# Four attention and FFN pairs on one core: the deep layers' mask put into PSUM by ScalarE, their layer loop written out, and 128-row scores in the first attention

## The chip, the cores and the metric

The kernel runs on 1 core of a Trainium2 chip. The metric is the device time of one execution in microseconds; the time of a version is the median of several runs. The engines are named as in the profile: PE (TensorE: matmuls and transposes), PEld (its weight loads), DVE (VectorE), ACT (ScalarE), POOL (GpSimd) and SP (it issues the DMAs).

## What is computed

`x` is 4 sequences of 512 tokens with 128 features, `ctx` 4 contexts of 77 tokens. Four blocks follow one another, each `x = x + xattn(layernorm(x), ctx)` and then `x = x + ffn(layernorm(x))`. The change touches the first attention and the last FFN.

```python
# L0: cross-attention, 16 heads of 8 features, scores clipped at 10000
attn = jnp.einsum('bhqd,bhkd->bhqk', q, k) * D ** (-0.5)
attn = jax.nn.softmax(jnp.clip(attn, -CLAMP, CLAMP), axis=-1)
x = jnp.einsum('bhqk,bhkd->bqhd', attn, v).reshape(B, Nq, Cq) @ Wo + bo

# L3's "FFN": 6 layers of local attention and a gated FFN
mask = (it < jb) | (it > jb + w) | (jb == -1)          # windows of w = 32 tokens
sim = jnp.einsum('bhwie,bhwje->bhwij', bq, bk2) * QK_SCALE   # 16 heads of 64
attn = jax.nn.softmax(jnp.where(mask, -jnp.finfo(sim.dtype).max, sim), -1)
out = jnp.einsum('bhwij,bhwje->bhwie', attn, bv2)
...
for i in range(DEPTH):                                  # DEPTH = 6
    x = attn_layer(shift_tokens(x), Wqkv[i], q_scale[i], k_scale[i], Wo[i]) + x
    x = ffn_layer(shift_tokens(x), ln_g[i], ln_b[i], W1[i], b1[i], W2[i], b2[i]) + x
```

## The kernel before

Every engine has its own program; semaphores order them. Each stage's work is a list of slots, written by hand, which all engines walk in the same order: an engine carries out the slots of the list that are its own. `x` stays in SBUF, features on partitions.

**First attention (L0).** A unit is one of 32 groups: a sequence's 512 queries in two halves, times four groups of four heads. `kbd_` holds the keys as block-diagonal columns: for a head, only its 8 rows are not zero. The scores of a unit (slot "s", L366) are two matmuls, one for each 128 queries, of 4 x 77 columns; a float32 matmul is two passes, so a unit has four rows L366. Since the four heads of a group lie in one half of the 128 rows, the matmul takes only those 64 rows. Behind the scores come DVE's maximum and subtraction, a clip on POOL (L562), the exponential, sums, POOL's normalisation (L565), transposes (L380) and the product with the values (L389). The layernorm and the projection (L357) of the next sequence go between.

**Deep stream (`stream`).** A tile is 128 tokens; 6 layers of 16 tiles are 96 tiles. `slots` lists one turn; a slot ("sim", -2, 0) means: the scores' first half of the tile two before this turn's. So a turn works on several tiles at once. The kinds that the text speaks of, in PE's program unless another engine is named:
- qk 0 to 3 (L989): the four products of a tile with its query and key weights, 128x512 each, into two banks by turns. sq (ACT, L1128) squares each, n2 (DVE, L1182) sums it, uw (DVE, L1207 and L1211) multiplies it by rotary tables; ad and mul (POOL) finish it, and tr 0 to 3 (L996) transposes it.
- sim 0 and 1 (L1029): the scores, 64 matmul rows each with 64x32 weights, into the two banks `ps[4]` and `ps[5]` (together `pair`). They accumulate onto a mask that two matmuls with the identity (L1015, bf16) have put there. max (DVE, L1216) takes the row maxima of both banks, sub subtracts, exp (ACT, L1143) opens the next turn.
- pt, pv (L1039, L1052): transposes of the probabilities, product with the values, into the same two banks; out (DVE, L1233) scales it into SBUF and raises `lot`; ot (L1063) transposes that, wo (L1073) projects it into `ps[7]`.
- tr, v, pt and ot use two banks in turn (a ring); ACT evacuates each (L1156) and raises `ring_ev`.
- FFN, once in four tiles: fin (L235) and fback (L241), the layernorm's transposes; fg 0 to 2, each a gate product into `ps[6]` (L1091, gelu on ACT at L1171) and a value product into `ps[7]` (L1095); fstt (DVE, L1254) multiplies both and raises `fh`; fdown (L1103) is the last product.

Two waits in `stream_pe` matter: the mask's matmuls wait for `lot` of the tile before, and wo waits for `fh` of every fg ahead of it in the list, since both use `ps[7]`:

```python
pe.wait_ge(s["lblk"], SLACK + T)
pe.wait_ge(s["fh"], SLACK + L * 3 * NB + wo_at[J])
```

The first 12 turns are written out, then a loop on every engine runs five times over 16 turns (80 turns), with waits and weight addresses computed in registers, and the last turns are written out again:

```python
turns(0, range(-1, FULL))
with eng.Fori(0, DEPTH - 1) as L:
    turns(L, range(FULL, FULL + TL))
turns(0, range(FULL + (DEPTH - 1) * TL, DEPTH * TL + 11))
```

Of the kernel before, what the change touches and what calls it, by code (L numbers as in the profile page):

```python
# [50 lines left out]
def program(nc, A, out, x_dram, cw_dram):  # L51
    ctx = ExitStack()
    with ctx:
# [255 lines left out]
        def xscores(n):  # L309
            return xpair[n % 2][:, :].rearrange("p (a c) -> p a c", a=2)[:, :, 0:4 * KV]  # L310
# [10 lines left out]
        def xattn_pe(pe, i, stage):  # L321
# [25 lines left out]
            for kind, u, k in xwork(i):  # L347
# [11 lines left out]
                elif kind == "s":  # L359
                    pe.wait_ge(s["cen"], SLACK + U - 1)  # L360
                    pe.wait_ge(s["xr_ev"], SLACK + xring[(i, "q", b if clamp else u, 0)] + 1)
                    if clamp:
                        lo, q = 64 * (j % 4 // 2), j % 4
                        for a in range(2):
                            t = 2 * (j // 4) + a
                            mm = pe.matmul(xscores(u)[:, a, :], qx[lo:lo + 64, b % 2, t * TT:(t + 1) * TT],  # L366
                                           kbd_[n][lo:lo + 64, b, q * 4 * KV:(q + 1) * 4 * KV], start=True, stop=True)
                    else:
                        for t in range(NT):
                            mm = pe.matmul(xscores(u)[:, t // 2, t % 2 * 2 * KV:(t % 2 + 1) * 2 * KV],  # L370
                                           qx[:, j, t * TT:(t + 1) * TT],
                                           kbd_[n][:, b, j * 2 * KV:(j + 1) * 2 * KV], start=True, stop=True)
# [526 lines left out]
        def deep_pool(pool, stage):  # L899
# [21 lines left out]
            ("ot", -3, 0), ("shift", 1, 0), ("fres", -9, 0), ("sim", -2, 0), ("ad", 0, 2),  # L921
            ("qk", 0, 3), ("sq", 0, 3), ("ot", -3, 1), ("sim", -2, 1), ("fg", -8, 2), ("tr", -1, 2), ("n2", 0, 3),
            ("mul", -1, 3),
# [26 lines left out]
        def stream(eng, step):  # L950

            def turns(L, some):
                for turn in some:
                    for kind, lag, k in slots:
                        tile = due(turn, kind, lag)
                        if tile is not None and tile >= 0 and (not isinstance(L, int) or tile < DEPTH * TL):
                            step(eng, L, tile, kind, k)
            turns(0, range(-1, FULL))
            with eng.Fori(0, DEPTH - 1) as L:  # L960
                turns(L, range(FULL, FULL + TL))
            turns(0, range(FULL + (DEPTH - 1) * TL, DEPTH * TL + 11))

# [15 lines left out]
        def stream_pe(pe, L, J, kind, k):  # L979
# [28 lines left out]
            elif kind == "sim":  # L1008
                if k == 0:
                    pe.wait_ge(s["ring_ev"], SLACK + ring_no(L, ("tr", J, 3)) + 1)  # L1010
                    pe.wait_ge(s["lot"], SLACK + T)
                    if J == 0:
                        pe.wait_ge(s["blk"], SLACK + DEEP)
                    for par in range(2):
                        pe.matmul(ps[4 + par][:, :], identb[:, :],  # L1015
                                  maskb[:, 0 if t else 1, :, :].rearrange("p h j -> p (h j)"),
                                  start=True, stop=False)
                for c in range(4 * k, 4 * k + 4):
                    for w in range(4):
                        g = 4 * t + w  # L1020
                        for par in range(2):
                            q = qT[64 * par:64 * par + 64, t % 2, c, 32 * w:32 * w + 32]
                            if g % 2 or g == 0:
                                g0 = g - g % 2
                                keys = kT[64 * par:64 * par + 64, c, 32 * g0:32 * g0 + 64]
                            else:
                                keys = kT[64 * par:64 * par + 64, c, 32 * g - 32:32 * g + 32]\
                                    .rearrange("p (a j) -> p a j", a=2)[:, ::-1, :]
                            mm = pe.matmul(ps[4 + par][32 * w:32 * w + 32, 64 * c:64 * c + 64], q, keys,  # L1029
                                           start=False, stop=(c == 7))  # L1030
                if k:
# [9 lines left out]
            elif kind == "pv":  # L1041
# [4 lines left out]
                for c in range(4 * k, 4 * k + 4):  # L1046
                    for w in range(4):
                        g = 4 * t + w
                        for par in range(2):
# [3 lines left out]
                                           ptl[lo:lo + 64, c, 32 * w:32 * w + 32],  # L1053
                                           vals[lo:lo + 64, g // 2, 64 * c:64 * c + 64], start=True, stop=True)
                if k:
# [51 lines left out]
        def stream_act(act, L, J, kind, k):  # L1107
# [17 lines left out]
            elif kind == "sq":  # L1125
                act.wait_ge(s["qk_mm"], SLACK + n + 1)
                act.wait_ge(s["n2"], SLACK + n - 1)
                act.activation(sq[k % 2], ps[k % 2][:, :], ACT.Square).then_inc(s["sq"], 1)  # L1128
            elif kind == "rs":
                act.wait_ge(s["n2c"], SLACK + T + 1)  # L1130
# [306 lines left out]
        def _(pe):  # L1437
# [10 lines left out]
            xattn_pe(pe, 3, X3)  # L1448
            deep_pe(pe, Y)
            stream(pe, stream_pe)  # L1450

# [15 lines left out]
mixed rk rk_mm ksq rv v_mm mu xs lblk uw qk_mm rope ring_ev ring_mm lcen sim lot lo_mm ly n2 sq lex n2c rs tabs  # L1467
lnn rs0 nt ad lmx lsm lrc fh f_mm fblk fy gelu xs_ffn xf0 consts""".split()

# [92 lines left out]
```

## Time and profile before

| what | value |
|---|---|
| median of 3 runs | 3398.16 us (3397.38 to 3400.37) |
| the profiled execution's own time | 3403.99 us |
| its span, first to last instruction | 3402.2 us |
| PE busy | 3070.7 us (90% of the span) |
| DVE, ACT, POOL busy | 60%, 46%, 44% |
| deep stream, first to last exponential (L1143) | 1577.8 to 3358.2 us, 96 turns |

The times in the rows are microseconds from the start of the span. PE's matmuls are pipelined and their ends are modelled, so two matmul rows overlap a little; the distance between their starts is the better measure of what one costs. Of a row's bracket, the first number is the time that the engine stood idle before it and the name what ended that.

### The profile page before, as it was taken

To read this page: it belongs to the slowest core of one execution; us is meant where nothing else is said; L and a number is where in the kernel's file an instruction comes from. 1 tells how busy PE (TensorE), PEld (TensorE's weight loads), DVE (VectorE), ACT (ScalarE), POOL (GpSimd) and SP (SyncE) were. 2 spreads that over 40 slices of the span, in tenths; PEclk is the share of its full clock that TensorE was granted. 3 is DMA by queue.
4 is the path that set the end of the run, shared out by engine and by line. 5 is a ranking of instruction groups with operands and counts; after the bars stand their busy time and mean duration, and the time that the engine had idled before them with its cause. 6 is when DMAs were issued, how large, how long until landed. Compare 5 with 4: busy or idle time off the path is not lost.

```text
span 3402.2 us, 92031 instructions
## 1 busy us (share of the span) xinstructions
PE 3070.7 (90%) x35892; PEld 1724.1 (51%) x35892; DVE 2030.8 (60%) x3906; ACT 1575.1 (46%) x2844; POOL 1491.1 (44%) x1269
## 2 busy tenths in 40 slices
PE   7949989599599999887999999999999999999996
PEld 4524435255344444454555555555555555555554
DVE  4742225355422222357777877777777777777784
ACT  2412225255122222255565656655656565555563
POOL 4714432022244444345544554454455454454541
PEclk9959989699699999898999999999999999999998
DMA  2013410000344445101112111111111211121111
GB/s 78 1 38 108 127 51 1 0 1 3 95 125 122 117 122 126 32 13 32 34 27 52 41 33 46 40 34 33 47 46 27 51 36 40 28 48 44 34 27 33
DMA packets 66672, 169.54 MB, mean 50 GB/s; under 512 B 14529, under 2 KB 34146, under 8 KB 57538
## 3 DMA queue, kind: packets, MB, share of 16 engines
q1 hardware_dynamic: 66242, 163.56, 19.1%
q8 instruction: 300, 4.92, 0.6%
q14 instruction: 130, 1.06, 0.1%
HBM read 110.49 MB, written 2.69 MB: 33 GB/s over the span
## 4 chain that ended last, share of the span: by engine, by line
PE 28%; DVE 11%; issue 6%; ACT 3%; DVEq 1%; DMA 1%; POOL 0%; SPq 0%; POOLq 0%; ACTq 0%
PE ps L989 6%; PE ps L1005 4%; PE ps L1052 3%; PE ps L1029 3%; DVE lmx L1216 2%; DVE arena L1211 2%; PE ps L1073 2%; DVE lsm L1226 2%; PE ps L1063 2%; PE ps L1103 2%; PE ps L996 2%; PE ps L1091 2%; DVE arena L1207 1%; PE ps L1095 1%; ACT arena L1156 1%
## 5 line engine op out<-in xcount | busy, mean ns | idle before, releaser
L1268 POOL TENSOR_TENSOR arena<-arena 128x512 f32<-128x512 f32 x384 | 488.1, 1271 | 779.1 <-DVE arena L1211 779.1
L1156 ACT ACTIVATE arena<-ps 128x512 f32<-128x512 f32 x960 | 561.1, 595 | 311.1 <-PE ps L996 144.7
L764 POOL TENSOR_TENSOR arena<-arena 128x512 f32<-128x512 f32 x280 | 354.3, 1265 | 403.8 <-PE ps L622 271.7
L743 DVE TENSOR_TENSOR arena<-ps,arena 128x512 f32<-128x512 f32 x280 | 193.7, 692 | 543.8 <-PE ps L616 543.8
L989 PE MATMUL ps<-arena 128*128 128x512 f32 x768 | 410.2, 616 | 53.3 <-DVE arena L1211 46.4
L1272 POOL TENSOR_TENSOR arena<-arena,rs 128x512 f32<-128x512 f32 x384 | 400.7, 1044 | 67.2 <-DVE rs L1195 67.2
L653 ACT ACTIVATE arena<-ps 128x512 f32<-128x512 f32 x280 | 167.2, 597 | 561.7 <-PE ps L614 561.7
L1182 DVE TENSOR_REDUCE n<-arena 128x8 f32<-128x512 f32 x384 | 256.7, 669 | 184.6 <-ACT arena L1128 184.1
L1128 ACT ACTIVATE arena<-ps 128x512 f32<-128x512 f32 x384 | 228.8, 596 | 233.9 <-PE ps L989 233.3
L614 PE MATMUL ps<-arena 128*128 128x512 f32 x560 | 288.8, 597 | 9.4 <-DMA arena<-cw_M 9.4
L616 PE MATMUL ps<-arena 128*128 128x512 f32 x560 | 287.5, 595 | 0.0
L622 PE MATMUL ps<-arena 128*128 128x512 f32 x560 | 285.8, 592 | 1.3 <-POOL arena L764 1.3
L996 PE MATMUL ps<-cst,arena 128*128 128x128 f32 x1536 | 246.7, 283 | 16.8 <-POOL arena L1272 16.2
L1211 DVE TENSOR_TENSOR arena<-ps,arena 128x512 f32<-128x512 f32 x384 | 261.1, 680 | 0.0
L1207 DVE TENSOR_TENSOR arena<-ps,arena 128x512 f32<-128x512 f32 x384 | 261.1, 680 | 0.0
L996 PEld LDWEIGHTS ps<-cst,arena 128*128 128x128 f32 x1536 | 171.1, 141 | 163.0 <-issue 105.0
L1073 PEld LDWEIGHTS ps<-arena 128*128 128x128 f32 x1536 | 180.7, 193 | 79.3 <-issue 79.1
L1005 PE MATMUL ps<-arena 128*64 128x512 f32 x768 | 210.5, 627 | 5.6 <-ACT arena L1156 3.4
L565 POOL TENSOR_TENSOR arena<-arena,rc 128x616 f32<-128x616 f32 x96 | 116.8, 1217 | 208.7 <-DVE rc L530 208.6
L1073 PE MATMUL ps<-arena 128*128 128x128 f32 x1536 | 199.0, 283 | 1.5 <-ACT arena L1156 0.8
L223 POOL TENSOR_TENSOR rstd<-var,neghalf 128x4 f32<-128x4 f32 x56 | 58.2, 1040 | 320.0 <-DVE var L259 320.0
L1233 DVE TENSOR_TENSOR arena<-ps,lrc 128x1024 f32<-128x1024 f32 x96 | 117.5, 1224 | 126.2 <-PE ps L1052 125.4
(190 smaller groups left out, 4813.5 us busy)
## 6 DMA issues: line engine op xcount, KB each, us to landing
arena<-arena SPq DMA_DIRECT2D x384, 128.0 KB, 2.5
arena<-cw_M SPq DMA_DIRECT2D x33, 768.0 KB, 5.9
arena<-cw_M SPq DMA_DIRECT2D x34, 512.0 KB, 6.1
arena<-cw_M SPq DMA_DIRECT2D x14, 1024.0 KB, 5.5
arena<-cw_M SPq DMA_DIRECT2D x41, 256.0 KB, 4.0
arena<-in_Wqkv SPq DMA_DIRECT2D x36, 256.0 KB, 3.8
arena<-in_M2gu SPq DMA_DIRECT2D x48, 128.0 KB, 2.0
arena<-in_M2dn SPq DMA_DIRECT2D x48, 64.0 KB, 2.0
```

Source lines behind the costliest of these rows:

```text
L614: pe.matmul(ps[4 + st % 2][:, :], wgu[:, r, 0:128], xna[:, j * BT:(j + 1) * BT], start=True, stop=True).then_inc(s["gu_mm"], 1)
L616: pe.matmul(ps[6 + st % 2][:, :], wgu[:, r, 128:256], xna[:, j * BT:(j + 1) * BT], start=True, stop=True).then_inc(s["gu_mm"], 1)
L764: pool.tensor_tensor(hid[:, st % 3, :], gup[:, st % 2, :], cwb[r][:, j * BT:(j + 1) * BT], ALU.mult).then_inc(s["hid"], 1)
L989: pe.matmul(ps[k % 2][:, :], xs[:, at:at + TT], wqkv[:, k * HALF:(k + 1) * HALF], start=True, stop=True).then_inc(s["qk_mm"], 1)
L996: mm = pe.transpose(bank[:, c * TT:(c + 1) * TT], uu[:, 4 * (J % 2) + k, c * 128:(c + 1) * 128], ident)
L1005: mm = pe.matmul(bank[64 * par:64 * par + 64, :], xs[:, at + 64 * k:at + 64 * k + 64], wqkv[:, (4 + par) * HALF:(5 + par) * HALF], start=T ...
L1073: mm = pe.matmul(ps[7][:, 0:TT], wlo[:, c * 128:(c + 1) * 128], oT[:, c, :], start=(c == 0), stop=(c == 7))
L1156: act.activation(dst, src, ACT.Copy).then_inc(s["ring_ev"], 1)
L1207: dve.tensor_tensor(heads(u), heads(ps[k % 2][:, :]), cos.to_broadcast([128, 8, LD]), ALU.mult)
L1211: dve.tensor_tensor(halves(w), halves(ps[k % 2][:, :])[:, :, ::-1, :], sin.rearrange("p l (a e) -> p l a e", a=2).to_broadcast([128, 8, 2, ...
L1268: pool.tensor_tensor(u, u, ww[:, k, :], ALU.add).then_inc(s["ad"], 1)
L1272: pool.tensor_tensor(heads(u), heads(u), rs[:, p, 8 * k:8 * k + 8].unsqueeze(2) .to_broadcast([128, 8, LD]), ALU.mult).then_inc(s["rope"], 1)
```

## The change

Three edits:

1. In L0 the scores take all 128 rows instead of the 64 that hold the group's heads. The other rows of `kbd_` are zero, so the result is the same.
2. `turns` has no loop any more: all turns of the 96 tiles are written out, and all waits and addresses are constants.
3. The mask is put into both score banks by one ACT activation (new slot "mk", between tr 1 and the second fg), which raises `masked`. PE's two mask matmuls are gone; the score matmuls accumulate onto what ACT wrote. For that the banks' flags must stand on "accumulate": pv starts a new accumulation only with its first column group, and two matmuls of zeros open the banks before the stream. In the list, sim 0 moves behind the last qk, and sim 1 behind ot 1, fg 2 and tr 2.

```diff
@@ xattn_pe
                     if clamp:
-                        lo, q = 64 * (j % 4 // 2), j % 4
+                        q = j % 4
                         for a in range(2):
                             t = 2 * (j // 4) + a
-                            mm = pe.matmul(xscores(u)[:, a, :], qx[lo:lo + 64, b % 2, t * TT:(t + 1) * TT],
-                                           kbd_[n][lo:lo + 64, b, q * 4 * KV:(q + 1) * 4 * KV], start=True, stop=True)
+                            mm = pe.matmul(xscores(u)[:, a, :], qx[:, b % 2, t * TT:(t + 1) * TT],
+                                           kbd_[n][:, b, q * 4 * KV:(q + 1) * 4 * KV], start=True, stop=True)
@@ slots
-            ("tr", -1, 1), ("mul", -1, 2), ("fg", -8, 1), ("uw", 0, 2), ("fstt", -8, 1), ("fstat", -7, 0),
-            ("ot", -3, 0), ("shift", 1, 0), ("fres", -9, 0), ("sim", -2, 0), ("ad", 0, 2),
-            ("qk", 0, 3), ("sq", 0, 3), ("ot", -3, 1), ("sim", -2, 1), ("fg", -8, 2), ("tr", -1, 2), ("n2", 0, 3),
+            ("tr", -1, 1), ("mk", -2, 0), ("mul", -1, 2), ("fg", -8, 1), ("uw", 0, 2), ("fstt", -8, 1), ("fstat", -7, 0),
+            ("ot", -3, 0), ("shift", 1, 0), ("fres", -9, 0), ("ad", 0, 2),
+            ("qk", 0, 3), ("sq", 0, 3), ("sim", -2, 0), ("ot", -3, 1), ("fg", -8, 2), ("tr", -1, 2), ("sim", -2, 1), ("n2", 0, 3),
@@ stream
-            turns(0, range(-1, FULL))
-            with eng.Fori(0, DEPTH - 1) as L:
-                turns(L, range(FULL, FULL + TL))
-            turns(0, range(FULL + (DEPTH - 1) * TL, DEPTH * TL + 11))
+            turns(0, range(-1, DEPTH * TL + 11))
@@ stream_pe
                     pe.wait_ge(s["ring_ev"], SLACK + ring_no(L, ("tr", J, 3)) + 1)
-                    pe.wait_ge(s["lot"], SLACK + T)
-                    if J == 0:
-                        pe.wait_ge(s["blk"], SLACK + DEEP)
-                    for par in range(2):
-                        pe.matmul(ps[4 + par][:, :], identb[:, :],
-                                  maskb[:, 0 if t else 1, :, :].rearrange("p h j -> p (h j)"),
-                                  start=True, stop=False)
+                    pe.wait_ge(s["masked"], SLACK + T + 1)
+                    carry_wait(pe)
...
-                                           vals[lo:lo + 64, g // 2, 64 * c:64 * c + 64], start=True, stop=True)
+                                           vals[lo:lo + 64, g // 2, 64 * c:64 * c + 64], start=(c == 0),
+                                           stop=(c == 7), skip_group_check=True)
@@ stream_act
+            elif kind == "mk":
+                act.wait_ge(s["lot"], SLACK + T)
+                if J == 0:
+                    act.wait_ge(s["opened"], SLACK + 1)
+                act.activation(pair[:, :].rearrange("p (a h j) -> p a h j", a=2, h=8),
+                               maskb[:, 0 if t else 1, :, :].unsqueeze(1).to_broadcast([128, 2, 8, 64]), ACT.Copy)\
+                   .then_inc(s["masked"], 1)
@@ PE's program, before stream(pe, stream_pe)
+            pe.wait_ge(s["blk"], SLACK + DEEP)
+            for par in range(2):
+                mm = pe.matmul(ps[4 + par][:, :], zerob[:, 0:128], zerob[:, :], start=True, stop=True)
+            mm.then_inc(s["opened"], 1)
```

What the new list makes of PE's program is seen in a turn that carries the FFN's products. Before, these rows stand there, from the second fg to the third and the transposes behind it (L1091 and L1095 fg, L1063 ot, L1015 mask, L1029 sim, L989 qk, L996 tr):

```order
L1095 MATMUL ps<-arena 128x512 [waits lblk,fh]
L1063 MATMUL ps<-cst,arena 128x128 [waits ring_ev,lot]
L1063 MATMUL ps<-cst,arena 128x128 x3
L1015 MATMUL ps<-maskb,identb 128x512 [waits lot,ring_ev]
L1015 MATMUL ps<-maskb,identb 128x512
L1029 MATMUL ps<-arena 32x64 x32
L989 MATMUL ps<-arena 128x512 [waits xs,uw]
L1063 MATMUL ps<-cst,arena 128x128 [waits ring_ev,lot]
L1063 MATMUL ps<-cst,arena 128x128 x3
L1029 MATMUL ps<-arena 32x64 x32
L1091 MATMUL ps<-arena 85x512 [waits xn,gelu]
L1095 MATMUL ps<-arena 85x512 [waits lblk,fh]
```

In the changed kernel, whose lines have other numbers (L1088 fg's value, L1056 ot, L986 qk, L1021 sim, L1084 fg's gate, L993 tr), the same place of PE's program reads:

```order
L1056 MATMUL ps<-cst,arena 128x128 [waits ring_ev,lot]
L1056 MATMUL ps<-cst,arena 128x128 x3
L986 MATMUL ps<-arena 128x512 [waits xs,uw]
L1021 MATMUL ps<-arena 32x64 [waits ring_ev,masked]
L1021 MATMUL ps<-arena 32x64 x31
L1056 MATMUL ps<-cst,arena 128x128 [waits ring_ev,lot]
L1056 MATMUL ps<-cst,arena 128x128 x3
L1084 MATMUL ps<-arena 85x512 [waits xn,gelu]
L1088 MATMUL ps<-arena 85x512 [waits lblk,fh]
L993 MATMUL ps<-cst,arena 128x128 [waits ring_ev,rope]
L993 MATMUL ps<-cst,arena 128x128 x3
L1021 MATMUL ps<-arena 32x64 x32
```

The last qk stands ahead of sim 0, and the second half of the scores is now the last of the group, behind the third fg and the transposes.

On ACT, in the same turn, these rows stand before the change between the second square and the last (L1156 evacuations, L1171 gelu, L1121 and L1123 shift, L1128 square):

```order
L1156 ACTIVATE arena<-ps 128x512 [waits ring_mm] x2
L1171 ACTIVATE arena<-ps,lvec 128x512 [waits fh,f_mm]
L1156 ACTIVATE arena<-ps 128x512 [waits ring_mm]
L1121 ACTIVATE arena<-x 64x128 [waits fblk,qk_mm,blk,ring_mm]
L1123 ACTIVATE arena<-x 64x128
L1128 ACTIVATE arena<-ps 128x512 [waits n2,qk_mm]
```

And in the changed kernel (L1126 the mask, L1114 and L1116 shift, L1121 square):

```order
L1156 ACTIVATE arena<-ps 128x512 [waits ring_mm] x2
L1126 ACTIVATE ps<-maskb 128x1024 [waits lot]
L1171 ACTIVATE arena<-ps,lvec 128x512 [waits fh,f_mm]
L1156 ACTIVATE arena<-ps 128x512 [waits ring_mm]
L1114 ACTIVATE arena<-x 64x128 [waits fblk,qk_mm,blk,ring_mm]
L1116 ACTIVATE arena<-x 64x128
L1121 ACTIVATE arena<-ps 128x512 [waits n2,qk_mm]
```

The mask's copy stands ahead of the gelu, of ot's evacuation, of the shift and of the last square.

On DVE the head of the loop body shows what goes with the loop: the jump, and the small instructions that compute what to wait for.

```order
L960 UNCONDITIONAL_BRANCH
L960 ISA
L1188 TENSOR_TENSOR nt<-rs 128x32 [waits rs0]
L1189 ISA
L1190 SCALAR_TENSOR_TENSOR nt<-nt,n 128x32 [waits nt]
L1192 REGISTER_ALU
L1194 ISA [waits nt]
L1195 SCALAR_TENSOR_TENSOR rs<-nt,rs 128x32 [waits rope]
```

In the changed kernel the same work is three rows, with the waits on the instructions themselves:

```order
L1188 TENSOR_TENSOR nt<-rs 128x32 [waits rs0]
L1190 SCALAR_TENSOR_TENSOR nt<-nt,n 128x32 [waits nt]
L1195 SCALAR_TENSOR_TENSOR rs<-nt,rs 128x32 [waits rope,nt]
L1226 TENSOR_REDUCE lsm<-arena 128x16 [waits lex]
L1229 RECIPROCAL lrc<-lsm 128x16 [waits lsm]
```

## Rows read from the trace of the kernel before

**Rows 1.** Stages: busy us (instructions) per engine, PE's clock, DMA share, GB/s.
```profile
36.00:100.00 64.00, 62.16 (x215) 35.26 (x216) 40.12 (x100) 19.23 (x34) 36.21 (x25) 1.00 0.00 1
137.00:168.00 31.00, 29.43 (x203) 17.31 (x204) 27.45 (x58) 17.77 (x32) 26.45 (x19) 1.00 0.01 1
```

**Rows 2.** Order of time, PE, first stage's score passes: start, length, row, idle.
```profile
35.78 6.80 PE L366 MATMUL ps<-arena 64*128 64x308 f32 x12
...
45.46 2.42 PE L366 MATMUL ps<-arena 64*128 64x308 f32 x4
...
102.81 1.30 PE L366 MATMUL ps<-arena 64*128 64x308 f32 x4
...
117.92 1.30 PE L366 MATMUL ps<-arena 64*128 64x308 f32 x4
...
124.38 2.42 PE L366 MATMUL ps<-arena 64*128 64x308 f32 x4
...
136.88 1.30 PE L366 MATMUL ps<-arena 64*128 64x308 f32 x4
```

**Rows 3.** Order of time, PE, the next stage's first products.
```profile
249.70 2.05 PE L614 MATMUL ps<-arena 128*128 128x512 f32 x2 [4.58 <-DMA arena<-cw_M]
...
253.05 1.02 PE L614 MATMUL ps<-arena 128*128 128x512 f32 x2
```

**Rows 4.** Order of time, ACT, exponentials: fg, fdown, plain, fin turn; the loop's end.
```profile
1662.45 1.06 ACT L1143 ACTIVATE arena<-arena 128x1024 f32<-128x1024 f32 x1 [1.40 <-DVE arena L1221]
...
1683.93 1.05 ACT L1143 ACTIVATE arena<-arena 128x1024 f32<-128x1024 f32 x1
...
1703.00 1.06 ACT L1143 ACTIVATE arena<-arena 128x1024 f32<-128x1024 f32 x1 [1.33 <-DVE arena L1221]
...
1720.63 1.06 ACT L1143 ACTIVATE arena<-arena 128x1024 f32<-128x1024 f32 x1 [1.37 <-DVE arena L1221]
...
1737.30 1.06 ACT L1143 ACTIVATE arena<-arena 128x1024 f32<-128x1024 f32 x1 [1.33 <-DVE arena L1221]
...
3251.29 1.06 ACT L1143 ACTIVATE arena<-arena 128x1024 f32<-128x1024 f32 x1 [1.42 <-DVE arena L1221]
```

**Rows 5.** Order of time, PE, idle before a row: straight code, then the loop's jump.
```profile
1717.72 0.33 PE L1029 MATMUL ps<-arena 64*32 64x64 f32 x10 [0.73 <-issue]
...
2038.19 2.04 PE L989 MATMUL ps<-arena 128*128 128x512 f32 x2 [3.57 <-DVE arena L1211]
```

**Rows 6.** Order of time, PE, an fg turn in straight code.
```profile
1676.29 0.60 PE L1063 MATMUL ps<-cst,arena 128*128 128x128 f32 x4
1676.72 0.59 PE L1015 MATMUL ps<-maskb,identb 128*128 128x512 bf16 x2
1677.25 0.86 PE L1029 MATMUL ps<-arena 64*32 64x64 f32 x64
1678.04 1.12 PE L989 MATMUL ps<-arena 128*128 128x512 f32 x2
...
1679.53 0.86 PE L1029 MATMUL ps<-arena 64*32 64x64 f32 x64
1680.32 1.09 PE L1091 MATMUL ps<-arena 128*85 128x512 f32 x2
...
1682.10 0.60 PE L996 MATMUL ps<-cst,arena 128*128 128x128 f32 x4
...
1685.10 2.08 PE L1073 MATMUL ps<-arena 128*128 128x128 f32 x16
```

**Rows 7.** Order of time, DVE, the same fg turn: maximum, third gated product.
```profile
1680.43 1.22 DVE L1216 TENSOR_REDUCE lmx<-ps 128x16 f32<-128x1024 f32 x1
...
1684.10 0.74 DVE L1254 SCALAR_TENSOR_TENSOR arena<-ps,lvec,arena 85x512 f32<-85x512 f32 x1
```

**Rows 8.** Order of time, a fin turn: ACT's evacuations, then DVE's maximum.
```profile
1730.85 1.09 ACT L1156 ACTIVATE arena<-ps 128x512 f32<-128x512 f32 x2 [0.41 <-PE ps L996]
...
1734.79 1.22 DVE L1216 TENSOR_REDUCE lmx<-ps 128x16 f32<-128x1024 f32 x1
```

More of the change, by code:

```diff
@@ L1029, in stream_pe @@
                             mm = pe.matmul(ps[4 + par][32 * w:32 * w + 32, 64 * c:64 * c + 64], q, keys,
-                                           start=False, stop=(c == 7))
+                                           start=False, stop=(c == 7), skip_group_check=True)
                 if k:
@@ L1467 @@
 mixed rk rk_mm ksq rv v_mm mu xs lblk uw qk_mm rope ring_ev ring_mm lcen sim lot lo_mm ly n2 sq lex n2c rs tabs
-lnn rs0 nt ad lmx lsm lrc fh f_mm fblk fy gelu xs_ffn xf0 consts""".split()
+masked opened lnn rs0 nt ad lmx lsm lrc fh f_mm fblk fy gelu xs_ffn xf0 consts""".split()
 def constants():
```

## The prediction

> **What bounds the kernel now.** I read the table of stages first, then the rows of instructions in order of time, stage by stage.
>
 Unit 18 takes 6.46 us (117.92 to 124.38): there the next sequence's layernorm comes back, and PE waits.
>
> The deep stream (96 tiles, one turn each) is a ring of waits between PE and DVE. A turn is seen best between two exponentials of the softmax (L1143). Every fourth turn carries the FFN's products ("fg turn"), the one behind it the FFN's last product ("fdown turn"), the one ahead of it the FFN's layernorm ("fin turn"). In straight-line code, before the loop starts, I read 21.48 (fg), 19.07 (fdown), and 16.67 (fin) us [rows 4]; the plain turn is as long as the fin turn within 0.1. The 80 turns inside the loop take 3251.29 - 1737.30 = 1513.99 us [rows 4].
>
> In an fg turn the order of PE's rows [rows 6] is what matters: output transposes (ot), mask, scores (sim 0), the last qk product, ot, sim 1, third FFN product, query transposes (tr), and in the next turn the output projection (wo). DVE's row maximum at 1680.43 starts as sim 1 ends (1679.53 + 0.86 = 1680.39); from it an unbroken chain on DVE leads to the FFN's third gated product, 1684.10 + 0.74 = 1684.84 [rows 7]. The projection wo writes the bank that this product reads (PE waits on fh), and starts at 1685.10, 0.26 later [rows 6]. So maximum and wo hang together there.
>
> **Part 1, 128-row scores in L0.** Same passes, same columns; what can change is the clock. Two passes over all 128 rows take 2.05 us at 249.70, and the next pair of that line, at 253.05, 1.02 us, with nothing but such passes between [rows 3]: full-array passes raised the clock. Twelve 64-row passes in a row, 6.80 us from 35.78, did not: the next group still took 2.42 us [rows 2]. With 128 rows that opening run is like the run at 249.70, so I let the clock rise by the end of that run. Units 3 to 12 then take 10 x 3.02 + 3.44 (one layernorm pause, 6.46 - 3.02) = 33.6, and I add 3.5 for time at the low level behind the pauses: 37 instead of 57.35, gain 20. Units 18 to 20 take 136.88 - 117.92 = 18.96 now, 3 x 3.02 + 3.44 + 2 = 14.5 then, gain 4.5; the start gives 0.5. **-25 us.** Bounds: 0 if the clock doesn't rise, 31 if it never falls again.
>
> A rule of the Trainium skill (TensorE: Matmul & The Clock Gate, Part 3) speaks against this part: matmuls over few rows that lie in different row groups run at the same time, which 128 rows give up. Here the twelve passes took 6.80 us, more than 0.5 apart, one after the other [rows 2], so there is nothing to give up. By that rule, if half of the 128 passes (0.33 each at the high level, 1.30 / 4) had run beside others, the change would cost 21 us; that is the sixth case below.
>
> **Part 2, layers written out.** The loop runs five times, so four jumps go. At the first of them PE is idle for 3.57 us [rows 5]. Besides, registers are no longer computed for the waits. Both together: 80 turns at straight-line pace are 20 x (21.48 + 19.07 + 2 x 16.67) = 1477.8 us, against 1513.99: 36.2 less. I take off 8: in the twelve straight-line turns PE once ran out of instructions inside a score group, 0.73 us [rows 5], which is 5 us over 80 turns, and I keep 3 back since that sample holds no change of layer and so no wait for new weights. **-28 us**, between 14 (four jumps at 3.57) and 36.
>
> The Trainium skill (Runtime: NRT & Kernel Launch, Instruction fetch mechanics) says that a taken branch out of the fetched pages stalls for a fetch, and that straight code is prefetched and its fetch mostly hidden. The row at 2038.19 agrees with the first half [rows 5]; the 0.73 us in straight code shows that the second is not whole. By the rule alone the 5 us would not be taken off.
>
> **Part 3, mask by ACT, scores later.** Removed: two mask matmuls a tile, 1677.25 - 1676.72 = 0.53 us of PE's order [rows 6]. Added on ACT: one copy of 128x1024 into the banks. No ACT row writes PSUM; the nearest is the 128x1024 exponential, 1.06 us [rows 4], from below two evacuations' worth, 1.09 for a pair of 128x512 [rows 8], so I take 1.06 (0.95 to 1.3). Behind it on ACT stand the evacuation of ot, the next tile's shift and the square of the last qk product. It waits for DVE's out, done by then.
>
> What moves: the last qk product goes ahead of sim 0, sim 1 behind the third FFN product and behind tr. So sim 1 starts, counted from the first ot, by this much later:
> - in a plain or fdown turn: -0.53 (mask) + 0.43 (four transposes, 1676.29 to 1676.72) = -0.1. The qk product comes 1.3 earlier, but the maximum needs sim 1 as well, and sim 0 now needs ACT's copy, which ends in these turns just as qk ends. Gain at most 0.1, I take 0.04 x 50 = 2 us.
> - in an fg turn: -0.53 + 1.78 (1680.32 to 1682.10) + 0.43 = +1.68. The maximum starts at 1682.1, the gated product ends at 1686.5, wo starts near 1686.55 instead of 1685.10: +1.45. PE has nothing else to do and stands idle for about 2 us. From wo to the FFN's last product and the third qk product PE runs without a pause, so this goes through: 23 turns x 1.45 = 33 us lost.
> - in a fin turn: ACT evacuates tr and ot as a pair from 1730.85 [rows 8]; the copy goes between them, 1731.34 to 1732.40. Then sim 0 0.79, two sets of transposes 0.43 each and sim 1 0.86: 1734.9 to 1735.1, against the maximum's 1734.79 [rows 8]. +0.25 x 23 = 6 us.
>
> **+37 us**, between -4 (if the later maximum is paid by slack, with the 0.1 of every turn's matmuls and tenths on ACT left over) and +50 (ACT's copy 0.2 longer in three of four turns). The two opening matmuls lie under ACT's table load at the stream's start: nothing.
>
> **Sum.** -25 - 28 + 37 = -16. The profiled execution took 3404.0 us (span 3402.2), which gives 3388; the median of the runs, 3398.2, is 5.8 lower, so I predict **3382 us**.
>
> **Rivals.**
> 1. The first stage's clock doesn't rise: part 1 brings nothing, +9, 3407 us. For it: the clock stayed low through 57 us in which PE was all but always busy. Against: rows 3.
> 2. The later maximum has no price: wo isn't held, the gains of parts 1 and 2 stand, -25 - 28 - 4 = -57, 3341 us. It needs 1.5 us of slack between maximum and wo; rows 6 and 7 show 0.26.
> 3. The other side: the new pause ahead of wo lowers the clock. Place: PE's idle 2 us in every fg turn. At the jump's 3.57 us pause the two passes behind it took 2.04 us [rows 5] where the same work takes 1.02 [rows 3]; 23 times 1.0 to 2.0 is 23 to 46, so 3415 us with 33. It decides from the point where 2 us of idling act like 3.57.
> 4. Straight code starves: PE's fetch pauses (0.73 each) come about once in two turns instead of once in twelve, and eat the 28: 3410 us.
> 5. Row groups did overlap, as the rule above has it: +21, 3403 us.
>
> **How the numbers follow.** 0.59 for the forecast, whose own range is 3366 to 3400 (part 1 and 2 by 6 each, part 3 by 10). 0.08 for rival 1, 0.16 for 2, 0.07 for 3, 0.09 for 4, 0.01 for 5. A measurement of this kernel tells 0.2% (7 us) from no change, so faster means under 3391, slower over 3405. Forecast: 0.45 faster, 0.11 same, 0.03 slower. With rival 2 faster is 0.61; rivals 1, 4 and 5 straddle the upper line (0.07 same, 0.11 slower), rival 3 adds slower. So 0.61, 0.19, 0.20. The range, 3342 to 3412, leaves out half of rival 2 below, most of 3 and part of 1 and 4 above, about 0.2.
>
> **What the next profile would show.** Part 1: four L366 passes in 1.30 us by 50 us, units 3.0 apart, the stage shorter by 25 us. Part 2: no PE idle of 3.57 us at four places, the plain turn 16.6 us. Part 3: ACT rows of about 1.06 us from the mask, DVE's maximum in fg turns waiting for PE, PE idle 2 us ahead of wo for DVE's gated product, fg and fdown turns together 1.5 us longer than 40.55. The prediction falls if wo in the changed kernel follows its v product at once, or if score passes of 2.4 us are still there at 80 us.

## The result, and the profile after

The changed kernel takes 3460.8 us (median of four runs, 3456.6 to 3463.8) against 3398.4 for the kernel before: a ratio of 1.0182, 95% interval 1.0164 to 1.0200. The forecast was 3382 us, with a range from 3342 to 3412. The profiled execution took 3463.8 us, its span 3462.0.

The first stage went the way that was forecast. In TensorE's order of time, the score passes (start, length, row, idle ahead of it) answer to [rows 2], and the next stage's first products to [rows 3]:

```profile
40.14 1.30 PE L366 MATMUL ps<-arena 128*128 128x308 f32 x4 [0.80 <-DVE arena L519]
44.89 1.99 PE L366 MATMUL ps<-arena 128*128 128x308 f32 x4
...
121.95 1.20 PE L366 MATMUL ps<-arena 128*128 128x308 f32 x4
124.95 1.20 PE L366 MATMUL ps<-arena 128*128 128x308 f32 x4
...
229.88 2.05 PE L614 MATMUL ps<-arena 128*128 128x512 f32 x2 [4.58 <-DMA arena<-cw_M]
```

The clock is up from the third unit on (1.30 us for four passes at 40.14, where the kernel before took 2.42 at 45.46), it falls for a few us behind the layernorm's pauses (1.99 at 44.89), and units are 3.00 us apart. The next stage starts at 229.88 instead of 249.70, 19.8 us earlier. Of these, 16.6 are left at the stream's first qk (1526.84, before 1543.4).

The stream lost far more. ACT's exponentials in order of time give its turns, as in [rows 4]. The first and the last row bound the same 80 turns as there. The five between them mark an fg, an fdown, a plain and a fin turn, in this order:

```profile
1726.08 1.06 ACT L1143 ACTIVATE arena<-arena 128x1024 f32<-128x1024 f32 x1 [2.66 <-DVE arena L1221]
...
1805.52 1.06 ACT L1143 ACTIVATE arena<-arena 128x1024 f32<-128x1024 f32 x1 [4.37 <-DVE arena L1221]
1827.70 1.06 ACT L1143 ACTIVATE arena<-arena 128x1024 f32<-128x1024 f32 x1 [2.01 <-DVE arena L1221]
1849.31 1.06 ACT L1143 ACTIVATE arena<-arena 128x1024 f32<-128x1024 f32 x1 [2.66 <-DVE arena L1221]
1867.43 1.06 ACT L1143 ACTIVATE arena<-arena 128x1024 f32<-128x1024 f32 x1 [3.98 <-DVE arena L1221]
1884.91 1.06 ACT L1143 ACTIVATE arena<-arena 128x1024 f32<-128x1024 f32 x1 [2.66 <-DVE arena L1221]
...
3301.31 1.06 ACT L1143 ACTIVATE arena<-arena 128x1024 f32<-128x1024 f32 x1 [2.66 <-DVE arena L1221]
```

The fg turn takes 22.18 us, the fdown turn 21.61, the plain turn 18.12 (it holds one of the pauses described as the third thing below), the fin turn 17.48; 80 turns take 1575.2 against 1514.0. Mean periods over these 80 turns (20 of each kind), from the same line of each kernel's trace, "commonest" being the value that most turns of the kind share:

| kernel | plain | fin | fg | fdown | 80 turns |
|---|---|---|---|---|---|
| before | 16.97 | 17.26 | 22.31 | 19.14 | 1514.0 |
| changed | 17.60 | 18.18 | 22.19 | 20.79 | 1575.2 |
| changed, commonest | 16.61 | 17.48 or 18.89 | 22.17 | 19.97 or 21.6 | |
| e6: parts 1 and 2 alone | 16.71 | 16.88 | 21.67 | 19.08 | 1486.9 |
| e3: changed, second score half up | 17.06 | 18.22 | 21.15 | 18.62 | 1501.1 |
| e7: e3, mask copy earlier | 16.68 | 17.40 | 21.09 | 18.59 | 1475.4 |
| e11: e7, 96 small instructions | 16.34 | 16.63 | 21.23 | 18.61 | 1456.2 |

Three things stand behind the changed kernel's numbers. **The late maximum.** TensorE's order of time in an fg turn, to be held against [rows 6]; the last row is the same place of the turn four later:

```profile
1820.75 0.86 PE L1021 MATMUL ps<-arena 64*32 64x64 f32 x64
...
1823.75 0.60 PE L993 MATMUL ps<-cst,arena 128*128 128x128 f32 x4
1824.28 0.86 PE L1021 MATMUL ps<-arena 64*32 64x64 f32 x64
...
1826.56 1.08 PE L1002 MATMUL ps<-arena 128*64 128x512 f32 x4
1829.85 3.33 PE L1066 MATMUL ps<-arena 128*128 128x128 f32 x16 [2.21 <-DVE arena L1254]
...
1909.24 2.02 PE L1066 MATMUL ps<-arena 128*128 128x128 f32 x16 [2.21 <-DVE arena L1254]
```

And DVE's, against [rows 7]:

```profile
1825.18 1.23 DVE L1216 TENSOR_REDUCE lmx<-ps 128x16 f32<-128x1024 f32 x1 [2.73 <-PE ps L1021]
...
1828.86 0.74 DVE L1254 SCALAR_TENSOR_TENSOR arena<-ps,lvec,arena 85x512 f32<-85x512 f32 x1
```

DVE waits 2.73 us for the second score half, its chain ends with the gated product at 1828.86 + 0.74 = 1829.60, and wo, idle for 2.21 us, follows 0.25 later. **The clock.** At 1909.24 the 16 products of wo take 2.02 us behind that pause; at 1829.85 they take 3.33. Of the two stretches the windows (length, busy us of the engines, clock granted, the column ahead of the last two) show the first at 0.50 (1.2 GHz), the second at 1.00:

```profile
1830.40:1833.70 3.30, 3.30 (x18) 3.30 (x17) 3.23 (x7) 0.53 (x2) 1.04 (x1) 0.50 0.00 0
1909.20:1911.30 2.10, 2.06 (x18) 2.09 (x19) 2.00 (x5) 1.13 (x3) 1.44 (x2) 1.00 0.00 0
```

Of the 22 fdown turns with this pause, the clock falls in 11. Nine of these take 21.5 to 21.65 us instead of 19.97. The other two take 23.0 and 23.5, but these also hold a pause of the next kind, of 1.29 and 1.58 us, so the clock costs about 1.6 us in each. **Pauses inside the scores.** Rows of one line, one after the other, in the second score half of a fin turn:

```profile
1800.40 0.76 PE L1021 MATMUL ps<-arena 64*32 64x64 f32 x52
1802.60 0.33 PE L1021 MATMUL ps<-arena 64*32 64x64 f32 x12 [1.44 <-issue]
```

TensorE stops for 1.44 us between two matmuls of one uninterrupted list, waiting for nothing that the profile knows. From 1500 to 3270 us there are 21 such pauses in score halves, mostly of 1.1 to 1.9 us. Grouped by line for 1630 to 3300 us (instructions, busy us, mean ns, idle ahead of them and its releasers), the second and the third thing carry these sums:

```profile
L1066 PE MATMUL ps<-arena 128*128 128x128 f32 x1352 | 185.0, 294 | 46.4 <-DVE arena L1254 46.4
L1021 PE MATMUL ps<-arena 64*32 64x64 f32 x10880 | 150.9, 224 | 42.9 <-issue 42.9
```

46.4 us are the pauses ahead of wo, 21 times 2.21. Of the 42.9, some 11 are waits for the mask in fin turns (22 of 0.49 us), the other 32 are pauses.

### The profile page after: what moved, and what is told of

Same layout as the page of the kernel before. It is cut to its first block and busy times, and to the rows that moved or that the text cites. A ratio compares the mean times of both kernels' runs of the same rounds, so it can differ in the third digit from the quotient of the medians.

```text
span 3462.0 us, 87128 instructions
## 1 busy us (share of the span) xinstructions
PE 3017.7 (87%) x35702; PEld 1710.5 (49%) x35702; DVE 2045.9 (59%) x3906; ACT 1659.6 (48%) x2940; POOL 1490.2 (43%) x1269
## 5 line engine op out<-in xcount | busy, mean ns | idle before, releaser
L1156 ACT ACTIVATE arena<-ps 128x512 f32<-128x512 f32 x960 | 555.8, 594 | 280.8 <-PE ps L1002 110.9
L986 PE MATMUL ps<-arena 128*128 128x512 f32 x768 | 410.9, 617 | 31.5 <-issue 30.2
L1121 ACT ACTIVATE arena<-ps 128x512 f32<-128x512 f32 x384 | 228.6, 595 | 120.3 <-PE ps L986 117.4
L1211 DVE TENSOR_TENSOR arena<-ps,arena 128x512 f32<-128x512 f32 x384 | 261.5, 681 | 0.0
L1066 PE MATMUL ps<-arena 128*128 128x128 f32 x1536 | 213.0, 296 | 52.3 <-DVE arena L1254 51.5
L1066 PEld LDWEIGHTS ps<-arena 128*128 128x128 f32 x1536 | 194.9, 206 | 128.9 <-issue 128.9
L993 PE MATMUL ps<-cst,arena 128*128 128x128 f32 x1536 | 241.9, 280 | 10.6 <-POOL arena L1272 9.5
L993 PEld LDWEIGHTS ps<-cst,arena 128*128 128x128 f32 x1536 | 174.4, 141 | 147.6 <-issue 81.4
L1143 ACT ACTIVATE arena<-arena 128x1024 f32<-128x1024 f32 x96 | 101.5, 1057 | 282.2 <-DVE arena L1221 282.2
L1021 PE MATMUL ps<-arena 64*32 64x64 f32 x12288 | 170.8, 225 | 47.6 <-issue 47.6
L1021 PEld LDWEIGHTS ps<-arena 64*32 64x32 f32 x12288 | 137.7, 105 | 140.6 <-issue 140.4
```

The costliest lines, as they stand in the source:

```text
L986: pe.matmul(ps[k % 2][:, :], xs[:, at:at + TT], wqkv[:, k * HALF:(k + 1) * HALF], start=True, stop=True).then_inc(s["qk_mm"], 1)
L993: mm = pe.transpose(bank[:, c * TT:(c + 1) * TT], uu[:, 4 * (J % 2) + k, c * 128:(c + 1) * 128], ident)
L1066: mm = pe.matmul(ps[7][:, 0:TT], wlo[:, c * 128:(c + 1) * 128], oT[:, c, :], start=(c == 0), stop=(c == 7))
L1156: act.activation(dst, src, ACT.Copy).then_inc(s["ring_ev"], 1)
L1211: dve.tensor_tensor(halves(w), halves(ps[k % 2][:, :])[:, :, ::-1, :], sin.rearrange("p l (a e) -> p l a e", a=2).to_broadcast([128, 8, 2, ...
```

## The experiments

Each ratio is to the kernel before on the same chip, where that took 3388.1 us (e1 to e4), 3387.0 (e5 to e8) and 3391.3 (e9 to e11).

**e1: layers written out, nothing else.**

```diff
-            turns(0, range(-1, FULL))
-            with eng.Fori(0, DEPTH - 1) as L:
-                turns(L, range(FULL, FULL + TL))
-            turns(0, range(FULL + (DEPTH - 1) * TL, DEPTH * TL + 11))
+            turns(0, range(-1, DEPTH * TL + 11))
```

> The kernel before with the stream's layers written out and nothing else. Theory A (straight code makes TensorE run out of instructions in the score rows by itself, but mildly in the old order: pauses of 0.3 to 0.75 us about twice in eight turns, each worth 0.6 to 1.0 us): 80 turns at straight pace are 36 us shorter, about 20 pauses give back 12 to 20, so 3374 to 3386 us. Theory B (the long pauses come with straight code whatever the order): some 24 pauses of 1.1 to 1.9 us as in the changed kernel, 36 to 40 us given back, 3398 to 3402 us. Theory C (only the new order starves): no pause of a length, 3362 us.

Measured: 3371.1 us, ratio 0.9946 (0.9931 to 0.9961). In its profile 80 turns take 1486.2 us, and the line of the scores and that of the product with the values together hold 3.8 us of idle time from 1630 to 3240 us. So straight code brings 27.8 us against the stream of [rows 4], and in the old order it does not starve: of the pauses theory C was right, A's time came out nearest. The whole run gained less than the stream does by that comparison; the kernel before was not profiled on this chip, so where the rest is can't be seen.

**e2: mask by ACT and later scores, with the loop and the 64-row passes** (the changed kernel with the lines of e1 and of the first stage put back).

> The kernel before with the mask by ACT and the later scores, the loop and the 64-row passes as they were. Theory A (the late row maximum costs 1.6 us in an fg and fdown turn together, the copy behind two evacuations 0.5 to 0.8 in a fin turn, and some of the new 2.2 us pauses ahead of wo bring a clock dip of 1.65 us): 23 x (1.6 + 0.6) = 50 and about 10 dips 16, so 3445 to 3470 us. Theory B (the mask part costs what the prediction said, and the rest is starvation of straight code): +37, 3430 to 3440 us. Theory C (the part costs only together with straight code): 3400 us.

Measured: 3496.7 us, ratio 1.0323 (1.0310 to 1.0336), worse than any theory said. The groups by line, 1630 to 3350 us, here with wo on L1069 and the scores on L1024:

```profile
L1069 PE MATMUL ps<-arena 128*128 128x128 f32 x1392 | 184.3, 287 | 46.6 <-DVE arena L1257 46.6
...
L1024 PE MATMUL ps<-arena 64*32 64x64 f32 x11008 | 153.0, 224 | 42.7 <-issue 41.5
```

Both idle sums of the changed kernel are there without straight code. The pauses do not come from writing the layers out.

**e3: the changed kernel, second score half moved up.**

```diff
-("ot", -3, 1), ("fg", -8, 2), ("tr", -1, 2), ("sim", -2, 1),
+("ot", -3, 1), ("sim", -2, 1), ("fg", -8, 2), ("tr", -1, 2),
```

> The changed kernel with one slot moved: the second score half stands directly behind the second output transposes again, ahead of the third fg and the query transposes. Theory A (the late maximum of fg turns is the price): TensorE's 2.2 us pause ahead of wo goes, with it 1.6 us in 23 pairs of turns (37 us) and the clock dips (11 x 1.65 = 18 us); the denser score rows may starve a little more (0 to 10 us): 3405 to 3420 us. Theory B (the copy on ACT is the price, since the first score half waits for it): 3445 to 3461 us.

Measured: 3369.2 us, ratio 0.9954 (0.9939 to 0.9969). By groups, 1630 to 3240 us:

```profile
L1066 PE MATMUL ps<-arena 128*128 128x128 f32 x1376 | 176.2, 281 | 0.4 <-issue 0.4
L1021 PE MATMUL ps<-arena 64*32 64x64 f32 x11008 | 152.4, 224 | 44.2 <-issue 44.2
```

The pause ahead of wo is gone, and 17 of 20 fdown turns are within 0.1 of 18.6 us. Theory A's cause is shown; the gain was larger than it said (80 turns 74 us shorter), as a plain turn too is 0.43 shorter, which is the four transposes that no longer stand ahead of the maximum. The pauses in the scores stayed.

**e4: the changed kernel with 64 small instructions on TensorE, once, ahead of the stream.**

```diff
             mm.then_inc(s["opened"], 1)
+            for _ in range(64):
+                carry_wait(pe)
```

> The changed kernel with 64 more small semaphore instructions in TensorE's program, once, ahead of the stream. Theory A (the pauses inside the second score half stand where a 16 KB piece of TensorE's program ends, since the piece before it, nearly all score rows, is used up faster than the next is brought): the pauses move 32 rows earlier in the run, to rows 10 to 30, where the piece before holds slower work, and shrink to under 0.7 us or go; others may appear at other places. Time 3420 to 3450 us. Theory B (the pauses belong to a place in the turn, such as weights, a wait or a layer change): same rows, same 3461 us.

Measured: 3444.2 us, ratio 1.0163 (1.0148 to 1.0178). The pauses of score and value rows over 0.3 us went from 26 to 12, those in score halves from rows 40 to 63 mostly to rows 15 to 42, and 80 turns are 21 us shorter. That speaks for A, but the new instructions themselves kept TensorE idle for 8.98 us, and the ratio's interval overlaps that of the changed kernel. By itself it was not enough.

**e5: 128-row scores alone** (the first hunk of the change).

> The kernel before with the first stage's 128-row scores alone. Theory A (they raise the clock early, and the first stage of before varies by itself between chips and runs): the stage ends its score rows at 145 to 148 us instead of 154 to 168, the whole is 9 to 20 us shorter than the kernel before on the same chip, the stream is unchanged (80 turns 1514 us). Theory B (what the stage gains is lost again behind it): 0 to 5 us shorter.

Measured: 3375.1 us, ratio 0.9957 (0.9941 to 0.9973), which is 11.9 us, within the 9 to 20 of theory A. The last score pass starts at 145 us. The stream was not quite unchanged: 80 turns take 1507.6 us, where A named 1514.

**e6: 128-row scores and written-out layers, no mask part.**

> The changed kernel without its mask part: 128-row scores and written-out layers, mask by TensorE, scores in the old places. Theory A (parts 1 and 2 add up, part 3 is the whole loss): 26 to 38 us shorter than the kernel before on the same chip, 80 turns 1478 to 1487 us, no pause over 1 us inside a score half. Theory B (straight code starves once its place shifts): pauses, 80 turns 1500 us or more, 0 to 15 us shorter.

Measured: 3351.4 us, ratio 0.9885 (0.9859 to 0.9910): theory A. By groups, 1630 to 3240 us, the scores stand on L1026:

```profile
L1026 PE MATMUL ps<-arena 64*32 64x64 f32 x11015 | 150.3, 224 | 1.6 <-issue 1.6
```

**e7: e3 with the mask's copy one slot earlier.**

```diff
-("tr", -1, 1), ("mk", -2, 0),
+("mk", -2, 0), ("tr", -1, 1),
```

> The kernel with the second score half moved up, and the copy of the mask one slot earlier on ACT, ahead of the evacuation of the second query transposes. Theory A (in fin turns the first score half waits 0.49 us for the copy): that wait goes, fin turns are 0.5 to 1.0 us shorter, 12 to 23 us less than the kernel with the second half moved up, so 30 to 42 us shorter than the kernel before. Theory B (the copy now delays the evacuation by about as much, and ACT waits for DVE's out in plain turns): no gain or up to 15 us lost against it. The pauses inside the score rows (22 of about 1.6 us) stay in both.

Measured: 3338.9 us, ratio 0.9847 (0.9820 to 0.9873): theory A, somewhat more than it said. Fin turns are 0.8 us shorter on the mean, plain ones 0.4. The waits of 0.49 us that the first score half has in the fin turns of e3 are gone.

**e8: e7 with the score halves in their places of the kernel before,** the last qk product between them again.

> As the run before, with both score halves in their places of the kernel before, so that the last qk product stands between them again; the mask still by ACT. Theory A (TensorE runs out of instructions where the two score halves stand too close together): no pause over 1 us is left inside score rows, which gives 35 us; but TensorE now waits 0.3 to 0.5 us for the copy in each turn, and the last qk product behind it, 30 to 45 us: 10 to 30 us shorter than the kernel before. Theory B (the copy into the banks or the missing mask products bring the pauses): 15 to 20 pauses stay, 0 to 25 us longer than the kernel before.

Measured: 3360.3 us, ratio 0.9912 (0.9884 to 0.9939). 18 pauses stayed in score halves, at the rows of e7 (57, 57, 54, 54, 52, 52 ...), but of about 1.0 us where e7's are 1.4. Theory A on the pauses fell: the distance of the halves sets their length, not whether they come. Its time, 27 us shorter, came about otherwise: ahead of the first score half TensorE waits 0.25 to 0.34 us in three turns of four, less than A said, and the pauses stay.

**e9, e10, e11: e7 with 32, 64 and 96 small instructions,** spread over TensorE's waits ahead of the stream.

```diff
             for b in range(NB):
+                for _ in range(8):        # 16, 24
+                    carry_wait(pe)
                 ln_pe_back(pe, NB * stage + b, 4 + b)
```

> The kernel with the mask copy early and the second score half up, with 32 small semaphore instructions more in TensorE's program, spread over its waits for the layernorm ahead of the stream, where they cost nothing. Without them it has 18 pauses inside score halves, at rows 57 to 44 in every second fin turn and 62 to 57 in plain turns of the second half. Theory A (a pause stands where a piece of TensorE's program ends): the pauses move about 16 rows earlier, to rows 41 to 28 and 46 to 41, and the plain turns of the first half get them too: 20 to 28 pauses, 1.1 to 1.5% faster than the kernel before. Theory B (the place in the turn decides): the same rows and 18 pauses, 1.5% faster.

> As the run before with 64 such instructions. Theory A: the pauses move 32 rows earlier, to rows 25 to 12, where the changed kernel with the same shift had 11 instead of 24: 6 to 12 pauses, 1.6 to 1.9% faster than the kernel before. Theory B: the same rows and 18 pauses, 1.5% faster.

> As the run before with 96 such instructions. Theory A: the pauses move 48 rows earlier, to the first rows of the second half or out of it, where slower work stands in the piece before: 0 to 6 pauses in score halves, some may come in the rows of the product with the values, 1.7 to 2.2% faster than the kernel before. Theory B: the same rows and 18 pauses, 1.5% faster.

Measured: 3360.0, 3333.2 and 3321.2 us, ratios 0.9906 (0.9885 to 0.9928), 0.9836 (0.9813 to 0.9859) and 0.9790 (0.9768 to 0.9812). By groups, 1630 to 3240 us, the score line of e7:

```profile
L1021 PE MATMUL ps<-arena 64*32 64x64 f32 x11264 | 156.1, 224 | 22.7 <-issue 22.6
```

of e9, with 32 instructions:

```profile
L1023 PE MATMUL ps<-arena 64*32 64x64 f32 x11008 | 154.0, 224 | 41.9 <-issue 41.9
```

of e10, with 64:

```profile
L1023 PE MATMUL ps<-arena 64*32 64x64 f32 x11264 | 155.6, 224 | 19.1 <-issue 18.5
```

and of e11, with 96:

```profile
L1023 PE MATMUL ps<-arena 64*32 64x64 f32 x11392 | 156.8, 224 | 11.1 <-issue 10.7
```

The pauses over 0.3 us in score halves are 18, 31, 15 and 13, and 80 turns take 1475.4, 1492.4, 1461.8 and 1456.2 us. A few instructions that do nothing, carried out once and in idle time, lengthen the stream by 17 us or shorten it by 19. B, the same rows and 18 pauses, is refuted. A's direction and its order hold, more at 32, fewer at 64 and 96, and the times of e10 and e11 lie where it put them; its counts were too low in all three (20 to 28, 6 to 12, 0 to 6). The pauses that e7 has moved as far as it said: those at rows 57 to 44 stand at 41 to 31 in e9 and, as far as they are left, at 25 to 20 in e10; those at 62 to 57 stand at 46 to 41 in e9 and at 30 to 28 in e10. What A had not counted are pauses that came into the score halves from the rows behind them, such as a set at rows 62 to 50 in e9. e11 is the best kernel of the study, 2.1% faster than the kernel before.

## Why the prediction was wrong

**Part 1** was right in its mechanism and too large: 25 against the 19.8 of the profile and 12 of e5. Behind each layernorm's pause the clock fell again, for which 3.5 us had been added; and what it is measured against moves. The last score pass of a 64-row kernel starts at 168.2 (before), 162.1 (e1) and 153.8 us (e2), that of the ten with 128 rows at 144.0 to 147.4. The 25 was worked out from the latest of the three. Units 3.00 us apart with 128 rows, against 3.02 with 64 at the higher clock, speak against rivals 1 and 5.

**Part 2** came out, 28 forecast and 27.8 in e1 by the 80 turns, in part by luck: of the 8 taken off, 5 were for pauses inside the scores, and e1 has 1.8 us of idle time in its score line. The row at 2038.19 [rows 5] was read as a wait for TensorE's own instructions, but it names DVE's L1211 as what ended it. In e5, which keeps the loop, the pauses at the four jumps (3.1 to 3.2 us) are put down to "issue" and end 1.7 to 1.8 us after a transfer of TensorE's program, which speaks for that reading.

**Part 3** is where it failed: +37 forecast, and 1575.2 - 1486.2 (e1) = 89 in 80 turns, with another 15 in the turns ahead of and behind these (5.4 and 9.8 against the kernel before, worked out from the same rows and the spans). With 8 for part 1 this is the 76 us between the 3388 forecast for the profiled execution and 3463.8. Term by term:
- ACT's copy, 1.06 taken: right, 1.02 us in all 96.
- Plain turn, -0.04: right, 16.61 against 16.63 in the old order.
- Fg and fdown turns, +1.45 a pair: right, 22.17 + 19.97 = 42.14 against 40.55, +1.59. The maximum was late, wo waited for DVE, and TensorE stood idle for 2.21 us where "about 2" was said.
- Fin turn, +0.25: too small, it is 17.48 against 16.67, +0.81. In order of time, ACT against [rows 8]:

```profile
1877.95 0.60 ACT L1156 ACTIVATE arena<-ps 128x512 f32<-128x512 f32 x1 [0.42 <-PE ps L993]
1878.57 1.03 ACT L1126 ACTIVATE ps<-maskb 128x1024 f32<-128x1024 bf16 x1
```

TensorE:

```profile
1879.70 0.85 PE L1021 MATMUL ps<-arena 64*32 64x64 f32 x64 [0.49 <-issue]
...
1881.50 0.86 PE L1021 MATMUL ps<-arena 64*32 64x64 f32 x64
```

and DVE:

```profile
1882.39 1.23 DVE L1216 TENSOR_REDUCE lmx<-ps 128x16 f32<-128x1024 f32 x1 [0.43 <-PE ps L1021]
```

The copy ends 12.17 us after the turn's exponential (1867.43), not 11.77 as worked out, and from its end to the maximum it is 2.79, not 2.51. The steps were the right ones, each a little short, and nothing takes it up. 20 turns make 16 us, of which 5 were forecast.
- The clock behind the new pause, rival 3 with 0.07: it came in 11 of 22 turns. Each costs about 1.6 us, so 18 us. The forecast had named the place and the price, and had taken for granted that 2 us of idling pass where 3.57 did not; here they passed about every second time.
- The pauses, rival 4 with 0.09: price 28 forecast, about 32 in the idle sum of the score line. The mechanism was put in the wrong place. It was tied to straight code; e1 and e6 are straight code and have 1.8 and 1.6 us of it, e2 is a loop and has 41.5 with the waits for the mask. It goes with the new list of TensorE's instructions.

So the step that failed is in the sum: the stream's pauses were taken from twelve turns of the **old** order ("I take off 8") and carried over to the new one, and the two rivals were treated as alternatives to the forecast. They were not; the forecast's wait, the clock and the pauses came together. The 3388 forecast for the profiled execution plus 8 (part 1), about 11 (fin), 18 (clock) and 32 (pauses) is 3457 of the 3463.8 measured; the 7 us left were not traced to a cause.

There was also a gain that the forecast did not see. Without the late maximum, the mask's removal shortens every turn: the commonest plain turn of e7 is 16.15 us against 16.63 in e6, its fg and fdown turns 21.01 and 18.56 against 21.48 and 19.04, so 0.48 a turn, close to the 0.53 that the two mask products took [rows 6]. The change spent it by putting the second score half last.

**What makes the pauses.** The page's queue table of the changed kernel has two rows of instructions' own transfers (packets, MB):

```profile
q8 instruction: 287, 4.70, 0.6%
q14 instruction: 101, 0.83, 0.1%
```

On q8 that is 16.4 KB a packet. The trace holds 73881 instructions of TensorE (35702 matmuls, as many weight loads, and 2477 waits and the like), 257 for each of the 287 packets, so q8 carries TensorE's program and a packet some 256 instructions of it. A score half is 64 matmuls and 64 loads in 0.86 us, so two halves with the eight transposes between use up a packet's worth in the 2.6 us from 1798.60 on.

That TensorE then waits for the next packet can be read from the trace. The pause of 1.44 us shown above ends at 1802.60. In the window from 1799.70 to 1801.30 us the DMA view has one packet on q8; its 6.0% of 16 engines' 1.6 us are 1.5 us, and the packet's own record runs from 1799.72 to 1801.24:

```profile
q8 instruction: 1, 0.02, 6.0%
```

The changed kernel has 27 pauses of TensorE over 0.6 us between 1565 and 3350 us that are put down to "issue", most of them in score halves. Counted in TensorE's instructions, each stands a multiple of 256 behind the one before it, within two, and each ends 1.2 to 1.7 us after a packet on q8 has ended. In e3, e4 and e7 to e11 it is the same (13 to 38 such pauses, multiples of 256 within two, 1.0 to 1.9 us). So the pauses stand where one packet of the program ends and the next has come too late. The shifts agree: every 32 instructions put in move a pause by 16 rows, which are 32 instructions (e4, e9 to e11). That the pauses are shorter with slower work between the halves (e8) agrees too.

The Trainium skill (Runtime: NRT & Kernel Launch, Instruction fetch mechanics) says that instructions come in blocks of 16 KiB and that crossing from one to the next is mostly hidden; the packets agree, e6 with its 1.6 us agrees, and the changed kernel's 1.1 to 1.9 us pauses do not.

In the changed kernel eight turns hold 5376 to 5381 of TensorE's instructions, and 21 packets hold 5376, so a pause comes back every eight turns at nearly the same row. Why the kernels with the mask on TensorE have hardly any is settled in part. It is not that their packets end elsewhere: between 1600 and 3250 us, by the same count, 31 packets of e6 end at row 40 or later of a score half, and 26 of the changed kernel. But 18 of those 26 make a pause over 0.3 us, and 2 of the 31. What differs is when the next packet's transfer starts: 2.8 us (median) behind the end of the packet before it for the 18, 0.5 us for the 29 of e6 that make none. Why it starts sooner there is open. The turns of e6 have the two mask products and their 0.53 us ahead of the scores; putting these rows back without their time was not tried.

## What to carry to other kernels

A rival that adds a cost is not an alternative to the forecast: where the forecast itself makes a new pause, ask at once what the clock does behind it, and put both into one sum. Moving work on one engine past another's input is to be counted at the last of the inputs: here the engine that saved 0.48 us a turn lost 2.5 in each fg and fdown pair because the half that ends the wait was put last. In long runs of short instructions, look for idle time in the middle of a list put down to "issue", and for the instruction queue's packets just ahead of its end; before keeping or dropping an order on account of it, shift the program by a few dozen instructions and measure again.

## What the runs showed of the hardware

- In rows of short matmuls TensorE stopped, mostly for 1.1 to 1.9 us, where a 16 KB packet of its program, some 256 instructions, was used up, and went on 1.2 to 1.7 us after the next packet's transfer had ended. So 96 instructions that do nothing, ahead of the stream, are worth 19 us of it, and 32 cost 17.
- 64 small semaphore instructions in a row, behind each other on TensorE, kept its array idle for 8.98 us where 0.95 stood without them: about 0.13 us each.
- A 2.21 us pause of TensorE in a busy stream was followed by the lower clock (0.50 in the 3.3 us from 1830.40 on) in 11 of 22 cases.
